# Attention probabilities transposed on VectorE and moved by plain DMAs, with the last heads' filler work dealt out anew

**Trace summary.** The page is one execution under the profiler, slowest core; times in us unless marked ns, Lnnn a source line. Parts: engine busy times, 40 slices in busy tenths (PEclk is TensorE's granted clock), DMA queues, the critical chain, the costliest instruction groups (busy, mean ns, idle before and its releaser), DMA issues.

```text
span 2305.1 us, 29611 instructions; the slowest of 8 cores (2296.3 to 2305.1 us)
## 1 busy us (share of the span) xinstructions
PE 2200.1 (95%) x11456; PEld 1104.9 (48%) x11456; DVE 920.3 (40%) x1578; ACT 441.5 (19%) x640; POOL 168.8 (7%) x258
## 2 busy tenths in 40 slices
PE   4999999999999769999999999999999999999999
PEld 2646556556556224444444444444444444444444
DVE  5535555455456567212142214521412292222221
ACT  3632333333333211311111111111111100000000
POOL 0000000000000430000000000000000111111110
PEclk9999999999999989999999999999999999999999
DMA  9366546645647996344444444444444565575661
GB/s 263 88 88 108 88 71 98 101 76 91 109 71 111 183 166 160 103 73 73 73 73 73 74 74 73 73 74 73 75 74 74 84 106 101 91 138 106 123 110 55
DMA packets 230074, 226.03 MB, mean 98 GB/s; under 512 B 157488, under 2 KB 189360, under 8 KB 218544
## 3 DMA queue, kind: packets, MB, share of 16 engines
q0 software_dynamic: 60384, 135.28, 36.5%
q1 hardware_dynamic: 168976, 88.63, 17.2%
q10 hardware_dynamic: 576, 0.22, 0.0%
HBM read 304.31 MB, written 16.78 MB: 139 GB/s over the span
## 4 chain that ended last, share of the span: by engine, by line
PE 86%; DMA 7%; DVE 3%; ACT 2%; issue 2%; SPq 0%; DVEq 0%; ACTq 0%; POOLq 0%
PE pfd L657 19%; PE pfd L694 19%; PE pfd L659 19%; PE pfd L469 7%; PE pfd L456 6%; DMA arena<-arena 5%; PE pfd L459 4%; PE pfd L543 3%; PE pfd L612 3%; PE pfd L527 2%; DMA arena<-wk 2%; DVE arena L894 1%; ACT arena L768 1%; PE pfd L640 1%; DMA arena<-wv 1%
## 5 line engine op out<-in xcount | busy, mean ns | idle before, releaser
L657 PE MATMUL pfd<-arena 128*128 128x512 bf16 x2048 | 777.7, 380 | 5.2 <-ACT arena L778 4.9
L659 PE MATMUL pfd<-arena 128*128 128x512 bf16 x2048 | 777.6, 380 | 0.0
L694 PE MATMUL pfd<-arena 128*128 128x512 bf16 x2048 | 443.7, 380 | 3.1 <-DVE arena L986 3.1
L944 DVE TENSOR_TENSOR arena<-arena,pfd 128x512 bf16<-128x512 bf16 x128 | 88.0, 687 | 642.9 <-ACT arena L801 642.9
L657 PEld LDWEIGHTS pfd<-arena 128*128 128x128 bf16 x2048 | 200.7, 98 | 247.9 <-issue 7.2
L694 PEld LDWEIGHTS pfd<-arena 128*128 128x128 bf16 x2048 | 200.6, 98 | 245.9 <-issue 5.2
L659 PEld LDWEIGHTS pfd<-arena 128*128 128x128 bf16 x2048 | 200.6, 98 | 242.3 <-issue 1.6
L469 PE MATMUL pfd<-arena 128*128 128x256 bf16 x2048 | 237.4, 274 | 10.6 <-ACT arena L740 9.9
L456 PE MATMUL pfd<-arena 128*128 128x512 bf16 x1024 | 233.0, 383 | 6.3 <-DMA arena<-wk 6.2
L768 ACT ACTIVATE arena<-pfd,arena 128x256 bf16<-128x256 f32 (+7 forms) x128 | 156.2, 1220 | 395.1 <-DVE arena L894 333.8
L801 ACT ACTIVATE arena<-pfd 128x512 bf16<-128x512 f32 x128 | 76.4, 597 | 773.6 <-PE pfd L659 773.6
(11 more groups left out here) (62 smaller groups left out, 1122.3 us busy)
## 6 DMA issues: line engine op xcount, KB each, us to landing
arena<-w POOLq DMA_DIRECT2D x64, 1024.0 KB, 8.1
arena<-w POOLq DMA_DIRECT2D x128, 256.0 KB, 6.6
arena<-x SPq DMA_DIRECT2D x16, 1024.0 KB, 15.2
arena<-wv POOLq DMA_DIRECT2D x8, 1024.0 KB, 11.0
arena<-wk POOLq DMA_DIRECT2D x8, 1024.0 KB, 10.3
arena<-wq POOLq DMA_DIRECT2D x8, 1024.0 KB, 9.8
arena<-wo POOLq DMA_DIRECT2D x4, 2048.0 KB, 18.3
arena<-x SPq DMA_DIRECT2D x32, 256.0 KB, 6.7
```

The source lines that it names most:

```text
L657: e.matmul(pf(2 * (n % 2)), w[:, dc * 128:(dc + 1) * 128], rhs, start=(dc == 0), stop=(dc == NDC - 1))
L659: ins = e.matmul(pf(2 * (n % 2) + 1), w[:, D + dc * 128:D + (dc + 1) * 128], rhs, start=(dc == 0), stop=(dc == NDC - 1))
L694: ins = e.matmul(pf(4 * half + q), hid[place[blocks[i]]][:, half * 512 + q * 128:half * 512 + (q + 1) * 128], w2_at[c][2 + i // 2][:, (i % ...
```

**Starting point.**

- time, median of 3 (lowest to highest): 2307.39 us (2304.91 to 2334.24)
- profiled execution: time, span of its slowest core: 2306.62 us, 2305.1 us
- busy share of the span: TensorE matmul, weight load: 95%, 48%
- busy share: VectorE, ScalarE, GpSimd: 40%, 19%, 7%
- TensorE busy, 200 to 700 us / 750 to 900 us: 488.1 of 500 us / 110.3 of 150 us
- granted TensorE clock, 200 to 700 us / 750 to 900 us: 0.98 to 1.00 / 0.86 to 0.90
- DMA: queue q1 (hardware), packets, share of 16 engines: 168976, 17.2%

**Reference program.**

```python
def attn(x):
    q, k, v = x @ w_q + b_q, x @ w_k + b_k, x @ w_v + b_v          # 16 heads of 128
    logits = einsum('bthd,bThd->bhtT', q, k) * rsqrt(128)
    logits = logits - 1e10 * (1 - causal_mask)
    w = softmax(logits, axis=-1)
    return einsum('bhtT,bThd->bthd', w, v).reshape(4, 2048, 2048) @ w_o + b_o

def ffn(x):
    hidden = silu(x @ W1.T) * (x @ W3.T)                            # 8192 wide
    return fwht(hidden) @ W2.T                                      # Walsh-Hadamard, normalised

x = x + attn(layernorm(x))                                          # x: (4, 2048, 2048) f32
x = x + ffn(layernorm(x))
```

**Modification.** After the scale, VectorE transposes the probabilities in 32x32 blocks into `pb`, and four plain DMAs per slot (`exchange`) move the blocks to the layout that `weighted_values` now reads (`ptT4`). The probabilities have two buffers instead of three. Half of the K and Q groups of the last pair move from the slots of the pair before into head 14's slots; head 15's slots take all halves of the output projection, now over 15 heads instead of 14. The order of the output projection, the loads of weights, the bias and the input rows, and the depth of the first stage's pipeline change too. The mask is stored in bf16, and is still added on VectorE.

```diff
+def stage_groups(stage):
+    k, q = [("k", stage, i) for i in range(8)], [("q", stage, i) for i in range(4)]
+    v = [("v", stage, i) for i in range(NTC)]
+    if stage == 1:
+        return v + k + q
+    if stage < 7:
+        return k + q + v
+    if stage == 7:
+        return k[0::2] + q[0::2] + v
+    return [("k", 7, i) for i in (1, 3, 5, 7)] + [("q", 7, i) for i in (1, 3)]
+
+def unit_table():
+    each = {stage: (2, 2, 2, 2, 3, 3, 3, 3) for stage in range(1, 7)}
+    each[7] = (1, 1, 1, 2, 2, 2, 2, 3)
+    each[8] = (1, 1, 1, 1, 2, 2, 2, 2)
+    each[9] = (2, 3, 3, 4, 5, 5, 5, 5)
+    table, number = [], 0
+    for stage in range(1, 10):
+        groups = stage_groups(stage) if stage < 9 else [("o", 0, n) for n in range(16)]
...
 def projection_order():
-    out = []
-    for t in range(NQC):
-        out += [(2, t), (0, t), (1, t)]
-    return out + [(3, t) for t in range(NQC)]
+    return ([g for t in range(NQC) for g in ((2, t), (0, t))] +
+            [g for t in range(NQC) for g in ((1, t), (3, t))])
...
-        pr = [view((36 + 4 * i) * KB, BF16, T) for i in range(3)]
+        pr = [view((36 + 4 * i) * KB, BF16, T) for i in range(2)]
+        pb = [view(at * KB, BF16, T) for at in (44, 202)]
-        ptT3 = [ptT[i].rearrange("p (c q) -> p c q", q=512) for i in range(2)]
+        ptT4 = [v.rearrange("p (x c j) -> p c x j", x=16, j=32) for v in ptT]
-        mask_sb = view(200 * KB, F32, 256)
+        mask_sb = view(200 * KB, BF16, 256)
...
+            def exchange(U):
+                s = U % 8
+                n, wide = 32 * (2 * s + 2), 32 * (8 if s < 4 else 16)
+                for a in range(4):
+                    at = ((s % 4) * 4 + a) * wide
+                    e.dma_start(out=ptT[s // 4][:, at:at + n],
+                                in_=pb[U % 2][32 * a:32 * a + 32, 0:4 * n].rearrange("i (b r) -> i b r", b=4)
+                                ).then_inc(d_pt[U % 4], 16)
...
-                e.wait_ge(v_scale, U + 1)
+                e.wait_ge(v_block, U + 1)
                 if head > 0 and s % 4 == 0:
                     e.wait_ge(p_av, 2 * head - 1 + grp)
-                e.dma_start_transpose(out=ptT3[grp][:, 0:2 * s + 2, (s % 4) * 128:(s % 4 + 1) * 128],
-                                      in_=pr[U % 3][:, 0:key_cols(s)]).then_inc(d_pt[U % 4], 16)
+                exchange(U)
...
-            for j in range(NTC + 1):
+            for j in range(NTC + 2):
+                if j >= 2:
+                    e.wait_ge(a_ev1, 2 * (j - 1))
...
-                    v_group(0, j - 1, 6 + (j - 1) % 2)
+                    v_group(0, j - 2, 6 + j % 2)
...
-                if U >= 3:
-                    e.wait_ge(d_pt[(U - 3) % 4], 16 * ((U - 3) // 4 + 1))
+                if U >= 2:
+                    e.wait_ge(v_block, U - 1)
...
-                probs = pr[U % 3][:, 0:key_cols(s)]
+                probs = pr[U % 2][:, 0:key_cols(s)]
                 e.tensor_scalar(out=probs, in0=probs, scalar1=rl[:, col], scalar2=None,
                                 op0=ALU.mult).then_inc(v_scale, 1)
+                e.wait_ge(v_scale, U + 1)
+                if U >= 2:
+                    e.wait_ge(d_pt[(U - 2) % 4], 64 * ((U - 2) // 4 + 1))
+                e.transpose(pb[U % 2][:, 0:key_cols(s)].rearrange("p (b c i) -> p b c i", b=4, i=32),
+                            probs.rearrange("p (c i b) -> p b c i", b=4, i=32)).then_inc(v_block, 1)
...
-                for hc in range(7 * (f % 2), 7 * (f % 2) + 7):
-                    ins = e.matmul(pf(4 + n % 2), attnT[:, hc * TQ + t * 128:hc * TQ + (t + 1) * 128],
-                                   wo_sv[db][:, hc * 512:(hc + 1) * 512], start=(hc == 0), stop=(hc == 13))
+                for hc in range(0, 7) if part == 0 else range(7, 15):
+                    ins = e.matmul(pf(bank), attnT[:, hc * TQ + t * 128:hc * TQ + (t + 1) * 128],
+                                   wo_sv[db][:, hc * 512:(hc + 1) * 512], start=(hc == 0), stop=(hc == 14))
```

More of the change, by code:

```diff
@@ L39, in key_cols, with eviction_counts @@
     return 256 * (s + 1)
[L42 to L55, removed]
+def stage_groups(stage):
[16 more added lines that the diff above has]
+        groups = stage_groups(stage) if stage < 9 else [("o", 0, n) for n in range(16)]
+        units = []
+        for kind, it, i in groups:
+            units += [(kind, it, i, part, number) for part in range(1 if kind == "v" else 2)]
+            number += 1
+        for u in range(16 if stage < 8 else 8):
+            n = each[stage][u % 8]
+            table.append(units[:n])
+            units = units[n:]
+        assert not units, stage
+    return table
+def eviction_counts():
+    out, kq, v, o = [("k", 11), ("k", 12)], 12, 16, 0
+    for stage in range(1, 10):
+        for kind, it, i in (stage_groups(stage) if stage < 9 else [("o", 0, n) for n in range(16)]):
+            if kind == "v":
+                v += 1
+                out.append(("v", v))
+            elif kind == "o":
+                o += 1
+                out.append(("o", o))
+            else:
+                kq += 1
+                out.append(("k", kq))
+    return out
 def projection_order():
-    out = []
-    for t in range(NQC):
-        out += [(2, t), (0, t), (1, t)]
-    return out + [(3, t) for t in range(NQC)]
+    return ([g for t in range(NQC) for g in ((2, t), (0, t))] +
+            [g for t in range(NQC) for g in ((1, t), (3, t))])
 def butterfly_order():
@@ L232, in build_nc @@
         wv_s = view(184 * KB, BF16, NDC * 256)
-        mask_sb = view(200 * KB, F32, 256)
+        mask_sb = view(200 * KB, BF16, 256)
         xrow = [view(at * KB, F32, D) for at in (136, 144, 152, 160, 56, 64, 4)]
         n_x = len(xrow)
-        xln = pr
-        bob_s = [view(202 * KB, F32, 1024), view(20 * KB, F32, 1024)]
-        wo_tail = view(12 * KB, BF16, 2 * 2 * 512)
+        xln = [view((36 + 4 * i) * KB, BF16, D) for i in range(3)]
+        bob_s = view(20 * KB, F32, D)
+        wo_tail = [view(at * KB, BF16, 512) for at in (201, 206)]
         x1 = view(72 * KB, F32, NQC * D)
         x1_3 = x1.rearrange("p (t n) -> p t n", t=NQC)
-        wo_sv = [view((168 + 16 * i) * KB, BF16, 16 * 512) for i in range(2)]
+        wo_sv = [view(at * KB, BF16, 16 * 512) for at in (184, 168)]
         xln2 = [view(68 * KB, BF16, D), view(202 * KB, BF16, D)]
@@ L267, in build_nc @@
         d_pt = [sem(f"d_pt{i}") for i in range(4)]
-        d_bob, d_x1out = [sem(f"d_bob{i}") for i in range(2)], sem("d_x1out")
+        d_bob, d_x1out = sem("d_bob"), sem("d_x1out")
         d_wotail = sem("d_wotail")
@@ L305, in _ @@
             load_x(2)
+            e.wait_ge(d_wv, 16)
             load_x(3)
[L307 to L314, removed]
+            for tc in range(4, NTC):
+                e.wait_ge(d_x[(tc - 2) % n_x], 16 * ((tc - 2) // n_x + 1))
+                if tc >= n_x:
+                    e.wait_ge(v_ap1, tc - n_x + 1)
+                    e.wait_ge(a_ap1, tc - n_x + 1)
                 load_x(tc)
@@ L326, in _ @@
                 grp = s // 4
-                if U == 16 * (NG - 1) - 8:
-                    e.dma_start(out=bob_s[0][:, :], in_=bob_h[:, 0:1024]).then_inc(d_bob[0], 16)
-                e.wait_ge(v_scale, U + 1)
+                e.wait_ge(v_block, U + 1)
                 if head > 0 and s % 4 == 0:
                     e.wait_ge(p_av, 2 * head - 1 + grp)
-                e.dma_start_transpose(out=ptT3[grp][:, 0:2 * s + 2, (s % 4) * 128:(s % 4 + 1) * 128],
-                                      in_=pr[U % 3][:, 0:key_cols(s)]).then_inc(d_pt[U % 4], 16)
-                u = U - 16 * (NG - 1)
+                exchange(U)
+                u = U - 8 * (NH - 1)
                 if u == -1:
-                    e.wait_ge(p_v, 16 * NG)
+                    e.wait_ge(p_kq, 12 * NG)
                     for n in range(4):
                         load_own(n)
-                elif 0 <= u < 14:
-                    load_own(4 + 2 * u)
-                    load_own(5 + 2 * u)
+                elif 0 <= u < 7:
+                    for n in range(4 + 4 * u, 8 + 4 * u):
+                        load_own(n)
             for t in range(NQC):
-                e.wait_ge(v_x1, 24 + t + 1)
+                e.wait_ge(v_x1, 18 + 2 * t)
                 e.dma_start(out=x1_hbm[t * 128:(t + 1) * 128, :],
@@ L366, in _ @@
         def _(e):
[L367 to L382, removed]
-                    e.wait_ge(p_v, 16 * g)
-                    e.dma_start(out=wv_s[:, :], in_=wv_h[rows, :], max_dma_last_dim=DESC).then_inc(d_wv, 16)
@@ L385, in _, with load_weights @@
-            e.wait_ge(p_kq, 12 * NG)
+            def load_weights(w, src, g, arrived):
+                e.dma_start(out=w[:, :], in_=src[g * 128:(g + 1) * 128, :]).then_inc(arrived, 16)
+            load_weights(wv_s, wv_h, 0, d_wv)
+            e.wait_ge(d_x[1], 16)
+            load_weights(wk_s, wk_h, 0, d_wk)
+            e.wait_ge(d_wk, 16)
+            e.wait_ge(d_x[5], 16)
```

(201 more changed lines are left out.)

36 lines of the change are left out of this document (14 added, 22 removed).

**Forecast.** Attention was to become bound by VectorE's loop: 2307 us before, plus 28 lost there, less 15 at the end of attention, less 6 for projection tail and start, gives 2314, rounded up to 2318 us; range 2265 to 2370.

**After the run.** Slower: a run takes 3.8% more time than it did.

The changed kernel is slower: 1.038 times the time before, 95% interval 1.0205 to 1.0555. It took 2401.15 and 2405.87 us; further executions, of this kernel and of the others, fell into a state in which the cores of a die show a lower granted clock, and are left out throughout. The profiled execution took 2405.87 us, with a span of 2404.3 us, against 2305.1 us before: 99.2 us more.

A forecast was written before the change was run, and what follows sets the result against it.

The forecast's parts named there:

- the engine that would bound attention: Attention before 742 us: VectorE's serial loop over a slot becomes the bound, a loss of 25 to 30 us.
- 4 of rounding up: Whole kernel: the summed 2314 us was rounded up to 2318 us for poorer overlap.
- The price of the transpose: VectorE, each attention slot: a transpose costs what the reduction costs for as many columns, 1.36 us on average, 151 us for 111.
- The room: VectorE, 100 to 742 us: its 134.8 us of waiting for TensorE over 111 slots can take the transposes.
- 10 us of gaps: VectorE's attention loop: about 0.1 us of gap with each transpose, another 10 us over 111 slots.
- The end of attention and the start: End of attention returns some 15 us; the deeper pipeline at the start perhaps 3 us.
- the three waits that it named: TensorE, end of attention: 15.7 us for transposing DMA, 14.2 for exponential, 9.4 for late partial sums; some 15 of 39 return.
- the 3 us for the projection's tail: Output projection's tail: one head's product fewer there returns hardly 3 us.

**Why the prediction was wrong.**

The prediction said 2318 us, 2265 to 2370, most likely no change above 2%. The kernel takes 2401 to 2406 us, 1.038 times the time before. It named the engine that would bound attention and the sign there; the size, and what the rest would return, were wrong. Of the 88 us that it missed, 55 lie in heads 0 to 13 (83.2 us lost, 28 forecast) and 33 in the rest of the kernel (16.0 us lost, where 21 were to come back, less 4 of rounding up).

**Main cause.** The block transpose makes VectorE's serial loop over a slot (mask, maximum, wait for the exponential, reciprocal, scale, transpose) longer than TensorE's work of a slot, and VectorE sets the pace of heads 0 to 13: 699.7 us instead of 616.5. Without its waits for TensorE (19.5 us) VectorE's loop takes 680.2 of these 699.7 us, 6.07 a slot; TensorE's work of a slot took 5.18 us (580.2 in all) with the transposing DMA put back. In that kernel, which keeps all else of the change, the heads take 599.3 us and the whole 2309.89 us, 0.9988 times the time before. So the new way of transposing costs 97.5 us of the span, and beside the transposing DMA the rest of the change costs nothing measurable.

**The price of the transpose: right.** The estimate of 1.36 us a slot, taken from the reduction, met a measured 1.38 (154.4 us for 112 slots, against 151 us forecast for 111). The Trainium skill, "VectorE: DVE Perf Modes", section "The three transpose paths", gives 311 ns for a 128x128 bf16 block transpose on VectorE. The trace agrees: 446 ns at 256 columns and 2311 at 2048 are 1.04 ns a column, which puts 128 columns at an estimated 313 ns.

**The room: overrated, and it is the step that failed.** The prediction set 151 us of transposes and 10 us of gaps against 134.8 us that VectorE had waited for TensorE between 100 and 742 us, as if an engine's idle time were one sum, and got a loss of 26 us. VectorE's ledger of the two traces for heads 0 to 13 gives busy time +140.2 us (475.3 - 335.0), waits for the transfers +22.3, waits for the scale +18.5, waits for the exponential +2.8, waits for TensorE -101.5 (121.0 to 19.5); the sum is 82.3, of 83.2 measured. The room was smaller from the start: 14.6 us of the 134.8 were one wait ahead of the first slot, which no transpose can fill, so that the heads held 121.0. And 19.5 us of that stayed unused. Together that is 33.3 us (134.8 counted, 101.5 that fell away) of the 56 by which the sum was short; the other parts are the two waits below (22.3 and 8.5 us above the forecast) and 2.8 us for the exponential, less 11 us by which busy time grew less than forecast.

**Two waits were not in the sum.** The transpose must find its buffer emptied by the transfers of two slots before: 22.3 us, where the prediction had expected transfers to be only quicker. As a whole they were not: the last of a slot's four plain DMAs landed 4.4 us after the first was issued (median), where the one transposing DMA had landed after 3.9. With three buffers the wait went and the heads fell by 21.3 us. And the transpose waits about 0.18 us for the scale that it reads: 18.5 us in 102 slots, where the forecast had 10 us for gaps.

**Why the other idle time did not help.** VectorE idles 139.3 us of these heads waiting for the exponential, almost as long as the transposes take. But the transpose stood behind the scale, that is behind that wait, so it could not use it. Issued one slot later, ahead of the next slot's wait for the exponential, the same transposes cut that wait to 26.0 us and the heads to 630.7 us; the kernel took 2343.46 us. That shows 69 us of the loss to be the place in the loop. A plain copy in place of the transpose, 0.46 us on average instead of 1.38, with all waits kept, gave 616.3 us: most of the loss goes with the instruction's duration, as it does where one serial loop is the bound.

**The end of attention and the start: wrong sign.** The prediction returned 21 us there; the measurement is +4.3 us up to head 0, and +10.4 us from head 14 to the feed-forward part. At the end of attention the three waits that it named (for the transposing DMA, the exponential and the late partial sums) did fall, by 16.3 us (39.3 to 23.0), close to the 15 forecast. But the sum gave no price to the work moved there. The K and Q work moved out of heads 12 and 13 into head 14 is 96 products, 20.7 us at 0.216 us each (24 took 5.18 us in the trace before), and TensorE's busy time from head 14 on rose from 143.5 to 162.0 us. Heads 12 and 13 could not get shorter by it, since VectorE paced them: 97.8 us, against 88.1 before. With the transposing DMA they do get shorter, to 78.3 us, and then the end still waits 14.0 us for transfers and 11.5 us for the late partial sums: -17.2 us in heads 0 to 13, +11.7 us behind them, +6.0 us at the start. Why the start got longer, where 3 us were to come back, stays open, and the 3 us for the projection's tail were not measured by themselves.

**TensorE's granted clock** in heads 0 to 13 is 0.96 on average, 0.99 before and 1.00 with the DMA back; its busy time is 604.2 us against 580.2 for the same products. TensorE here waits 55.6 us for ScalarE's exponential, which waits for VectorE's maximum, and 22.6 us for VectorE's evictions, and its clock is lower in the same stretch. How much of the 97.5 us runs through the slower products was not separated; VectorE still waited 19.5 us for TensorE there, so at most that much of its time was lost to TensorE directly.

**What to carry to other kernels.**

Before moving work from a DMA to an engine, lay out that engine's loop over one tile with its waits in order: idle time counts as room only if the new instruction can be issued in it, and time spent waiting for a round trip (here the exponential) is closed to whatever stands behind that wait. Place the new step ahead of the next tile's wait, and price its hand-over too: the semaphore to the step before, and the buffers that its transfers must empty. Moving filler work between stages pays only in a stage that the filler's engine bounds, and its time has to be added where it lands.

**What the runs showed of the hardware.**

- A 32x32 block transpose of bf16 on VectorE cost what a reduction of f32 from PSUM costs for the same columns: 2311 and 2291 ns for 2048. The scale of the same bf16 tile took 752 ns.
- The transpose, which waits for the scale just ahead, began 0.17 to 0.18 us after its end (the scale of 583.04 us ended at 583.79, the transpose began at 583.97); the maximum behind the mask and the scale behind the reciprocal, which wait in the same way, began 0.10 and 0.11 us after it. The mask that follows the transpose, and does not wait for it, began at 586.21, 0.07 us before the end shown for the transpose. The Trainium skill, "VectorE: DVE Perf Modes", section "The DRAIN you can't avoid", reports a chain of copies for which a semaphore after each added nothing. Here the transpose's wait for the instruction just ahead took 18.5 us in 102 waits; with other instructions between the scale and the transpose no such wait is listed.
- The single plain DMAs landed in 2.0 to 2.8 us (medians by size), the transposing one in 3.4 to 3.9 us. But a slot needs four, issued one after the other 0.6 us apart, and the last landed 4.4 us after the first was issued (median of heads 0 to 13): a slot's blocks did not arrive sooner.
- The slow ones ran beside a load of a weight matrix: of the 192 plain DMAs that did, 66 took more than 6 us (the longest 12.9), of the 320 others none more than 5.5 us. This is a coincidence in the trace; no run moved the loads.
